# For three of a tile's eight heads, SP fetches the rows of the last pick with plain copies, and POOL's gather for them is left out

## The chip, the cores and the metric

The kernel runs on one core of one Trainium2 chip. A core has engines that run side by side, each with its own instruction stream: TensorE (PE), VectorE (DVE), ScalarE (ACT), GpSimd (POOL) and SyncE (SP), which computes nothing and issues transfers. Engines wait for one another by semaphores. Transfers (DMAs) are issued by an engine and carried out by 16 DMA engines. The metric is the device time of one execution in microseconds (us).

## The reference

A graph layer, then an attention layer whose keys and values are looked up in tables ("product keys"). The input x has 16 sequences of 512 tokens with 128 numbers each. Cut to what matters:

```python
x = x + gnn(layernorm(x), adj)             # two linear layers with batch norms over all tokens
x = x + ffn(layernorm(x))

def ffn(x):                                # 8 heads, 128 keys per half, tables of 8*16384 rows of 128
    q = (x @ Wq) * 128 ** -0.5
    s0, i0 = top_k(half-0 scores, 16);  s1, i1 = top_k(half-1 scores, 16)
    all sums s0[a] + s1[b], with index i0[a] + 128 * i1[b]
    best, pick = top_k(sums, 16);  w = softmax(best)
    k = sum_j w[j] * keys_table[head * 16384 + pick[j]]     # 16 rows per token and head
    v = sum_j w[j] * values_table[head * 16384 + pick[j]]
    out = causal_softmax(q @ k.T) @ v;  return out @ Wo
```

So every token fetches, for each of 8 heads, 16 rows. The host puts the two tables side by side, so that one row of `table` is 256 float32 numbers, 1024 bytes: 128 of the key, 128 of the value. The 8192 tokens make 64 tiles of 128 tokens (4 tiles a sequence).

## The kernel before

The graph layer runs first, some 170 us, and leaves its output on the chip. Then comes the loop over 64 tiles, one token per partition, and in it over 8 heads. A tile and a head are a unit; a unit has 16 picks per token.

**Picking** (DVE, lines 682 to 764). For a unit, DVE finds the 16 best sums of each token and packs their table rows. `pack_and_sort` writes `row_index[:, h, :]` (L756, 16 row numbers per partition) and increments `index_ready`, then makes the weights. This runs four units ahead of their use (`PREP_AHEAD`).

**Gathering** (POOL, L268 to L277). For each unit POOL waits until its indices are there (`index_ready`) and until the unit four places earlier has been combined (`combined`, which starts at 4), because the rows lie in a ring of 4 units (`big`, seen as `rows[partition, slot, pick, 256]`). Then it issues 16 indirect DMAs (L277), one per pick: each brings to every one of the 128 partitions the row that this token picked. They count on three semaphores by group: picks 0 to 7, 8 to 13, and 14 and 15.

**Combining.** DVE takes picks 0 to 7, weighs and adds them (`combine_part`, L769 to L777). PE takes picks 8 to 15 with diagonal weight matrices made by ACT (L368): `combine` at L535, picks 8 to 13 when group 1 is in, 14 and 15 when group 2 is in; then it adds DVE's part (L566) and increments `combined`. Between these PE, ACT and DVE do the attention of the unit before: scores of queries and keys (L545), maximum (L849), exponentials (L409), transposing (L559), values (L570), output (L591).

Each engine goes through a sequence in rounds `c` = 0 to 32: in round `c` unit `c` is combined and unit `c` - 1 attended. The order within a round is written out by hand; what is late holds up the engine that waits for it and all that stands behind it there.

**SP** (L238 to L251) issues, per tile, one load of a tile of x for later (`x_in`, L244, when `x1_stats` says a buffer is free) and one store of the result (L248, when `result_ready` says so), and waits until the store has landed.

The functions that the change touches, with the line numbers of the profile:

Of the kernel before, what the change touches and what calls it, by code (L numbers as in the profile page):

```python
# [20 lines left out]
P = 128  # L21
BATCH, SEQ = 16, 512
TILES = SEQ // P
HEADS = 8
NUM_KEYS = 128
TOPK = 16
# [5 lines left out]
RING = 4  # L32
# [3 lines left out]
SCORES_AHEAD = 5  # L36
NUM_KV = NUM_KEYS * NUM_KEYS
PAD_TILES = 3
GROUPS = [(0, DVE_ROWS), (DVE_ROWS, TOPK - 2), (TOPK - 2, TOPK)]
LOWEST = -3.4028234e38  # L40
MASKED = -3.0e38
# [11 lines left out]
ROW_SHIFT = 16  # L53
ROW_BIAS = 128
LOW_BITS = 15


class Chain:
# [19 lines left out]
def build(nc, x, adj, vecs, w1t, w2t, wqpk_t, keys_t, wq, table, wo, out):  # L78
# [6 lines left out]
    with ExitStack() as ctx:  # L85
        def sb(name, shape, dt=f32):
            return ctx.enter_context(nc.sbuf_tensor(name, shape, dt))

        def sem(name):
            return ctx.enter_context(nc.semaphore(name))  # L90
# [65 lines left out]
        got = sb("got", [P, 2, TOPK])  # L156
        got_row, got_high = sb("got_row", [P, TOPK], i32), sb("got_high", [P, TOPK], i32)
        row_index = sb("row_index", [P, HEADS, TOPK], u32)
        weight = sb("weight", [P, HEADS, TOPK])
        weight_sum = sb("weight_sum", [P, 1])  # L160
        weight_rsum = sb("weight_rsum", [P, HEADS])
# [39 lines left out]
        index_ready, weights_ready, diags_ready = sem("index_ready"), sem("weights_ready"), sem("diags_ready")  # L201
        part_ready = sem("part_ready")
        rows_in = [[sem(f"rows_in{g}_{h}") for h in range(HEADS)] for g in range(len(GROUPS))]
        combined, kv_ready, kq_mm, kq_ready = sem("combined"), sem("kv_ready"), sem("kq_mm"), sem("kq_ready")
        sim_ready, max_ready, probs_exp, probs_ready = (
            sem(n) for n in ("sim_ready", "max_ready", "probs_exp", "probs_ready"))
# [3 lines left out]
            sem(n) for n in ("y_done", "result_ready", "result_stored", "out_stored"))  # L210

        dve_own = sem("dve_own")
        dve_gate, pool_gate = sem("dve_gate"), sem("pool_gate")

        block = ctx.enter_context(nc.Block())

# [1 line left out]
        @block.sync  # L218
        def _(sp):
            sp.dma_start(adj_sb, adj.rearrange("(m p) n -> p m n", p=P)).then_inc(adj_in, 16)  # L220
            sp.dma_start(vec_sb[:, :], vecs).then_inc(small_in, 16)
            sp.dma_start(w1_sb[:, :], w1t).then_inc(small_in, 16)
            sp.dma_start(w2_sb[:, :, :], w2t).then_inc(small_in, 16)
            with sp.Fori(0, BATCH // 2) as b2_:
                for j in range(2):
                    n = b2_ * 2 + j

                    sp.wait_ge(x_norm_made, n + 1)
                    sp.dma_start(x_batch[:, j, :].rearrange("p (m d) -> p m d", m=TILES),
                                 x_tiles[bass.ds(n * TILES, TILES)].rearrange("m p d -> p m d")  # L230
                                 ).then_inc(x_batch_in[j], 16)
            sp.dma_start(wq_sb[:, :], wq).then_inc(attn_w_in, 16)
            sp.dma_start(wo_sb[:, :, :], wo).then_inc(attn_w_in, 16)
            for j in range(2):
                sp.dma_start(x_in[:, j, :], x_tiles[j]).then_inc(x_in_ready[j], 16)
            sp.wait_ge(x1_stats, 1)
            sp.dma_start(x_in[:, 0, :], x_tiles[2]).then_inc(x_in_ready[0], 16)
            with sp.Fori(0, BATCH) as b:  # L238
                for ti in range(TILES):
                    t = b * TILES + ti  # L240

                    sp.wait_ge(x1_stats, t + 2)
                    j = (ti + 1) % 2
                    sp.dma_start(x_in[:, j, :], x_tiles[bass.ds(t + 3, 1)].rearrange("a p d -> p (a d)")  # L244
                                 ).then_inc(x_in_ready[j], 16)

                    sp.wait_ge(result_ready, t + 2)
                    sp.dma_start(out_tiles[bass.ds(t, 1)].rearrange("a p d -> p (a d)"), result[:, ti % 2, :]  # L248
                                 ).then_inc(out_stored, 16)
                    sp.wait_ge(out_stored, t * 16 + 16)  # L250
                    sp.sem_inc(result_stored, 1)  # L251
            for j in range(2):
                sp.wait_ge(x_in_ready[j], 16 * len(range(j, BATCH * TILES + PAD_TILES, 2)))


        @block.gpsimd
        def _(pool):
            pool.memset(ident[:, :], 0.0).then_inc(consts_made, 1)
            pool.memset(causal[:, :], 0.0).then_inc(mask_made, 1)
            pool.wait_ge(consts_made, 1)  # L260
            pool.affine_select(out=ident[:, :], in_=ident[:, :], compare_op=ALU.not_equal, fill=1.0, base=0,
                               pattern=[[-1, P]], channel_multiplier=1).then_inc(consts_made, 1)
            pool.wait_ge(mask_made, 1)

            pool.affine_select(out=causal[:, :], in_=causal[:, :], compare_op=ALU.is_ge, fill=MASKED, base=0,
                               pattern=[[-1, P]], channel_multiplier=1).then_inc(mask_made, 1)
            pool.memset(gnn_out[:, BATCH * TILES * P:], 0.0).then_inc(memsets_made, 1)
            with pool.Fori(0, BATCH * TILES) as t:  # L268
                for h in range(HEADS):
                    s = t * HEADS + h  # L270
                    pool.wait_ge(index_ready, s + 1)  # L271
                    pool.sem_inc(pool_gate, 1)  # L272
                    pool.wait_ge(combined, s + 1)
                    pool.sem_inc(pool_gate, 1)  # L274
                    for g, (first, last) in enumerate(GROUPS):
                        for k in range(first, last):
                            pool.indirect_dma_start(  # L277
                                out=rows[:, h % RING, k, :], out_offset=None, in_=table,
                                in_offset=bass.IndirectOffsetOnAxis(ap=row_index[:, h, k:k + 1], axis=0)
                            ).then_inc(rows_in[g][h], 16)  # L280
# [161 lines left out]
        def _(pe):  # L442
# [71 lines left out]
            def score(u, h, j):  # L514
                mm(ps_scores[:, 0:2 * NUM_KEYS], x2_t[:, j, :],  # L515
                   fold[:, h, :, :].rearrange("p s k -> p (s k)"), start=True, stop=True).then_inc(scores_mm, 1)

            make_fold()
            pe.wait_ge(memsets_made, 3)
            pe.wait_ge(consts_made, 2)  # L520
# [6 lines left out]
            for u in range(SCORES_AHEAD):  # L527
                if u > 0:
                    pe.wait_ge(scores_ready, u)
                score(u, u, 0)  # L530
            pe.wait_ge(attn_w_in, 32)

            def combine(c, first, last):
# [4 lines left out]
            with pe.Fori(0, BATCH) as b:  # L538
                for c in range(UNITS + 1):
# [3 lines left out]
                    if c > 0:  # L543
                        pe.wait_ge(kq_ready, s)
                        mm(ps_sim[:, 0:(tp + 1) * P], q_t[:, jp, :], k_store[:, hp, 0:(tp + 1) * P],  # L545
                           start=True, stop=True).then_inc(sim_ready, 1)
                    if c < UNITS:
                        pe.wait_ge(diags_ready, s + 1)
                        pe.wait_ge(rows_in[1][h], (b * TILES + ti + 1) * (16 * (GROUPS[1][1] - GROUPS[1][0])))
                        combine(c, 0, 3)  # L550
                        if h == 1:
                            front_turn_y(b * TILES + ti + 1)
                        if h == 2:
                            front_turn_x2(b * TILES + ti + 1)
                        combine(c, 3, PE_ROWS - 2)
# [4 lines left out]
                                                       ident[:, :])  # L560
                        last.then_inc(probs_turned, 1)
                    if c < UNITS:
                        pe.wait_ge(rows_in[2][h], (b * TILES + ti + 1) * (16 * (GROUPS[2][1] - GROUPS[2][0])))
                        combine(c, PE_ROWS - 2, PE_ROWS)
                        pe.wait_ge(part_ready, s + 1)
                        mm(ps_kv[:, 0:2 * P], ident[:, :], kv_part[:, :], start=False, stop=True).then_inc(combined, 1)  # L566
                    if c > 0:
# [29 lines left out]
        def _(dve):  # L597
# [134 lines left out]
            def pack_and_sort(u, h):  # L732
# [15 lines left out]
                for p in range(2):  # L748
# [6 lines left out]
                own.wait()  # L755
                v.tensor_scalar(row_index[:, h, :], got_row[:, :], float(h * NUM_KV - ROW_BIAS), None,  # L756
                                ALU.add).then_inc(index_ready, 1)
                own.add(v.scalar_tensor_tensor(out=weight[:, h, :].bitcast(i32), in0=got[:, 1, :].bitcast(i32),
                                               scalar=(1 << LOW_BITS) - 1, in1=got_high[:, :],
                                               op0=ALU.bitwise_and, op1=ALU.bitwise_or))  # L760
# [1 line left out]
                own.add(v.reduce_sum(weight_sum[:, :], weight[:, h, :], axis=AX.X))  # L762
                own.wait()
                v.reciprocal(weight_rsum[:, h:h + 1], weight_sum[:, :]).then_inc(weights_ready, 1)

            def combine_part(h):

# [48 lines left out]
            for u in range(PREP_AHEAD):  # L816
                pick_halves(u, u % 2)
                pick_sums(u)
                pack_and_sort(u, u)
            dve.wait_ge(mask_made, 2)  # L820
            own.restart()

            with dve.Fori(0, BATCH) as b:
                for c in range(UNITS + 1):
# [19 lines left out]
                    if c > 0:  # L844
# [3 lines left out]
                        own.wait()  # L848
                        v.tensor_reduce(neg_max[:, jp:jp + 1], ps_sim[:, 0:(tp + 1) * P], AX.X, ALU.max,  # L849
                                        negate=True).then_inc(max_ready, 1)  # L850
                    if c < UNITS:
                        if h == 1:
                            if c > HEADS:
# [53 lines left out]
```

## Time and profile before

| What | us |
|---|---|
| median of 3 runs shown (10472.41 to 10474.22) | 10473.16 |
| the profiled execution | 10455.13 |
| its span, first to last instruction | 10453.3 |

| Engine | busy us | share of the span |
|---|---|---|
| PE | 4985.2 | 48% |
| DVE | 6468.3 | 62% |
| ACT | 2913.3 | 28% |
| POOL | 7754.5 | 74% |

The span is what the instructions cover; the profiled execution's time lies 1.8 us above it. DMA-issuing instructions of SP are not counted as busy, so SP has no share in the table; a row marked SPq shows them all the same, with their durations. "Issue" is time in which an engine waited for nothing that the profile shows. POOL's share is its gathers, whose spans are rough. Idle time of an engine that nothing waits for costs nothing.

### The profile page before, as it was taken

The page shows a single profiled execution, that of the slowest core. Times are in us where ns is not written, and L with a number is a line of the kernel's source. Part 1 is how long each engine was busy: PE and PEld are TensorE (multiplying, and loading weights), DVE is VectorE, ACT ScalarE, POOL GpSimd, SP SyncE. Part 2 cuts the span into 40 slices and gives each one's busy share as a digit, 9 for nine tenths or more (in the row PEclk, how much of TensorE's full clock was granted, in tenths as well). Part 3 has the DMA queues.
Part 4 walks back from the last instruction along what each step waited for, and adds up shares of the span by engine and source line. Part 5 has one row for each costly group of instructions (what it writes and reads, how often), then busy time and mean ns, then how long its engine had stood idle before and what let it go on. Part 6 is the DMA issues. An engine that isn't in the chain of part 4 may idle for free.

```text
span 10453.3 us, 92679 instructions
## 1 busy us (share of the span) xinstructions
PE 4985.2 (48%) x18140; PEld 3750.2 (36%) x18140; DVE 6468.3 (62%) x31083; ACT 2913.3 (28%) x9670; POOL 7754.5 (74%) x8201
## 2 busy tenths in 40 slices
PE   6444454544444444444444444445444444444444
PEld 3333333333333333333333333333333333333333
DVE  6665665666666666666666666566666665666666
ACT  3222222222222222222222222222222222222222
POOL 2777777777777777777777777777777777777776
PEclk8676666766767667676766767667676676766667
DMA  2333333333333333333333333333333333333333
GB/s 61 106 106 107 106 106 106 106 107 106 107 106 106 107 106 106 106 106 106 106 106 106 107 106 106 106 106 107 106 106 107 106 106 106 106 107 106 106 106 99
DMA packets 422512, 1096.62 MB, mean 105 GB/s; under 512 B 133680, under 2 KB 158896, under 8 KB 421808
## 3 DMA queue, kind: packets, MB, share of 16 engines
q0 software_dynamic: 393216, 1074.27, 35.8%
q1 hardware_dynamic: 28560, 15.15, 0.5%
q8 instruction: 175, 2.87, 0.1%
q14 instruction: 401, 3.28, 0.1%
q10 hardware_dynamic: 160, 1.05, 0.0%
HBM read 1085.74 MB, written 4.19 MB: 104 GB/s over the span
## 4 chain that ended last, share of the span: by engine, by line
POOL 71%; issue 23%; PE 3%; DMA 1%; DVE 0%; POOLq 0%; ACT 0%; DVEq 0%; ACTq 0%
POOL big L277 71%; PE bank L535 2%; DMA big<-table,row_index 1%; PE bank L475 0%; PE bank L502 0%; PE bank L566 0%; PE bank L486 0%; POOLq L271 0%; PE bank L559 0%; DMA keys_sb<-keys_t 0%; POOLq L274 0%; POOLq L272 0%; PE bank L449 0%; ACT big L325 0%; PE bank L457 0%
## 5 line engine op out<-in xcount | busy, mean ns | idle before, releaser
L277 POOL DMA_INDIRECT big<-table,row_index x8192 | 7753.3, 946 | 2678.0 <-issue 2665.2
L535 PE MATMUL bank<-big,diags 128*128 128x256 f32 x8192 | 3140.5, 550 | 4785.4 <-DMA big<-table,row_index 4771.9
L535 PEld LDWEIGHTS bank<-big,diags 128*128 128x128 f32 x8192 | 2250.2, 289 | 5497.8 <-issue 4463.2
L421 ACT ACTIVATE probs_t<-bank 128x512 f32<-128x512 f32 (+3 forms) x512 | 223.7, 437 | 5422.8 <-PE bank L559 5420.3
L772 DVE SCALAR_TENSOR_TENSOR bank<-big,weight,bank 128x256 f32<-128x256 f32 x3072 | 1504.6, 490 | 108.0
L368 ACT ACTIVATE diags<-ident,weight 128x128 f32<-128x128 f32 x4104 | 1349.5, 391 | 39.9 <-issue 39.9
L737 DVE SCALAR_TENSOR_TENSOR code<-sum_exp,picked 128x54 int32<-128x54 int32 x516 | 112.3, 218 | 1475.0 <-ACT sum_exp L364 1467.9
L769 DVE TENSOR_SCALAR bank<-big,weight 128x256 f32<-128x256 f32 x512 | 247.0, 482 | 817.1 <-DMA big<-table,row_index 762.2
L545 PE MATMUL bank<-k_store,q_t 128*128 128x512 f32 (+3 forms) x1024 | 422.4, 496 | 160.9 <-ACT q_t L437 159.8
L670 DVE TENSOR_TENSOR x<-bank,x_in 128x128 f32<-128x128 f32 x65 | 18.9, 291 | 759.9 <-PE bank L508 759.9
L409 ACT ACTIVATE probs<-bank,neg_max 128x512 f32<-128x512 f32 (+3 forms) x512 | 269.7, 527 | 628.1 <-DVE neg_max L849 628.1
L570 PEld LDWEIGHTS bank<-probs_t,v_store 128*128 128x128 f32 x2560 | 405.1, 210 | 49.3 <-ACT probs_t L421 16.1
L570 PE MATMUL bank<-probs_t,v_store 128*128 128x128 f32 x2560 | 406.0, 294 | 11.0 <-ACT probs_t L421 11.0
L559 PE MATMUL bank<-ident,probs 128*128 128x128 f32 x1280 | 269.4, 316 | 268.7 <-DVE probs L841 268.6
L559 PEld LDWEIGHTS bank<-ident,probs 128*128 128x128 f32 x1280 | 200.3, 170 | 372.5 <-DVE probs L841 314.2
L566 PE MATMUL bank<-kv_part,ident 128*128 128x256 f32 x1024 | 333.7, 410 | 0.0
L515 PE MATMUL bank<-fold,x_t 128*128 128x256 f32 x1034 | 326.1, 399 | 13.4 <-ACT scores L359 13.1
L846 DVE TENSOR_TENSOR bank<-bank,causal 128x128 f32<-128x128 f32 x512 | 152.8, 298 | 284.7 <-PE bank L545 279.6
L714 DVE TENSOR_TENSOR cand<-top 128x16 f32<-128x16 f32 (+3 forms) x2580 | 282.2, 176 | 17.7
L694 DVE FIND_INDEX8 top_i<-top,scores 128x8 uint32<-128x128 f32 x1032 | 281.2, 285 | 0.0
L700 DVE FIND_INDEX8 top_i<-top,rest 128x8 uint32<-128x128 f32 x1032 | 281.2, 284 | 0.0
L692 DVE MATCH_REPLACE8 rest<-top,scores 128x128 f32<-128x128 f32 x1032 | 276.9, 276 | 0.0
(120 smaller groups left out, 7283.6 us busy)
## 6 DMA issues: line engine op xcount, KB each, us to landing
big<-table,row_index POOLq DMA_INDIRECT x8192, 2.7
x_in<-x SPq DMA_DIRECT2D x67, 64.0 KB, 2.2
v_store<-x SPq DMA_DIRECT2D x16, 256.0 KB, 2.8
out<-result SPq DMA_DIRECT2D x64, 64.0 KB, 1.9
k_store<-adj SPq DMA_DIRECT2D x1, 1024.0 KB, 10.6
diags<-wqpk_t ACTq DMA_DIRECT2D x1, 512.0 KB, 7.6
keys_sb<-keys_t ACTq DMA_DIRECT2D x1, 512.0 KB, 9.7
wq_sb<-wq SPq DMA_DIRECT2D x1, 512.0 KB, 4.2
```

Source lines behind the costliest of these rows:

```text
L277: pool.indirect_dma_start(out=rows[:, h % RING, k, :], out_offset=None, in_=table, in_offset=bass.IndirectOffsetOnAxis(ap=row_index[:, h, ...
L368: one = act.activation(diags[:, j, k, :], ident[:, :], ACT.Copy, scale=weight[:, h, DVE_ROWS + k:DVE_ROWS + k + 1])
L515: mm(ps_scores[:, 0:2 * NUM_KEYS], x2_t[:, j, :], fold[:, h, :, :].rearrange("p s k -> p (s k)"), start=True, stop=True).then_inc(scores_m ...
L535: mm(ps_kv[:, 0:2 * P], diags[:, c % 2, k, :], rows[:, (c % HEADS) % RING, DVE_ROWS + k, :], start=(k == 0), stop=False)
L545: mm(ps_sim[:, 0:(tp + 1) * P], q_t[:, jp, :], k_store[:, hp, 0:(tp + 1) * P], start=True, stop=True).then_inc(sim_ready, 1)
L559: last = nc.tensor.transpose(ps_probs_t[:, m * P:(m + 1) * P], probs[:, m * P:(m + 1) * P], ident[:, :])
L566: mm(ps_kv[:, 0:2 * P], ident[:, :], kv_part[:, :], start=False, stop=True).then_inc(combined, 1)
L570: last = mm(ps_att[:, 0:P], v_store[:, hp, m, :], probs_t[:, m * P:(m + 1) * P], start=(m == 0), stop=(m == tp))
L694: own.add(v.max_index(top_i[:, p, 0:8], top[:, 0, p, 0:8], sc[:, p, :]))
L700: own.add(v.max_index(top_i[:, p, 8:16], top[:, 0, p, 8:16], rest[:, p, :]))
L714: own.add(v.tensor_tensor(out=cand[:, :, at:at + n * m].rearrange("p q (i j) -> p q i j", i=n), in0=top[:, :, 0, i0:i0 + n].unsqueeze(3).t ...
L772: own.add(v.scalar_tensor_tensor(out=ps_part[:, 0:2 * P], in0=rows[:, r, k, :], scalar=weight[:, h, k:k + 1], in1=ps_part[:, 0:2 * P], op0 ...
```

## The change

For heads 1, 4 and 7 (`SP_HEADS`, which are also `LATE_HEADS`) POOL leaves out the gather of pick 15 (`LATE`). Its 128 rows, one per partition, are fetched by SP, with 128 DMAs of one row each (`fetch_rows`).

For that the row numbers must get from a column of 128 partitions into SP's registers. DVE multiplies the column of pick 15 into byte addresses (`late_column`, right behind `row_index`); PE turns the column into one row of 128 numbers, in a free stretch of the bank of the scores (`turn_late_index`, behind the product of queries and keys of the next round); DVE copies that row to the memory of partition 0 (`copy_late_index`, behind the maximum of that round) and increments `late_index_ready`. SP waits for that and for `combined`, as POOL does, then loads 16 addresses at a time into registers and issues 16 copies, eight times over. PE waits for all 128 copies of a unit ahead of its last product, and clears their semaphore. SP's store and its load of x_in now stand at fixed places between the fetches: the store of the tile before behind the fetch of head 1, the load behind that of head 4. SP's loop is over pairs of tiles, with the first and the last tile written out.

```diff
+SP_HEADS = (1, 4, 7)
+LATE_HEADS = SP_HEADS
+LATE = TOPK - 1
+LATE_LOAD = 16
+ROW_BYTES = 4 * 2 * P
...
+def late_count(t, h):
+
+    return t * len(LATE_HEADS) + LATE_HEADS.index(h) + 1
...
+        def fetch_rows(eng, h, first, count):
+
+            for p0 in range(first, first + count, LATE_LOAD):
+                _, at = nc.values_load_multi_w_load_instructions(
+                    late_index[:, LATE_HEADS.index(h), p0:p0 + LATE_LOAD], engines=[eng.engine],
+                    min_val=0, max_val=(HEADS * NUM_KV - 1) * ROW_BYTES,
+                    skip_runtime_bounds_check_because="an index is h * NUM_KV plus two positions below NUM_KEYS")
+                for i in range(LATE_LOAD):
+                    p = p0 + i
+                    eng.dma_start(rows[p:p + 1, h % RING, LATE, :].bitcast(mybir.dt.uint8),
+                                  table_bytes[bass.ds(at[i], ROW_BYTES)].unsqueeze(0)).then_inc(late_rows_in[h], 16)
...
+            def fetch_late_rows(t, h):
+                if h not in SP_HEADS:
+                    return
+                sp.wait_ge(late_index_ready, late_count(t, h))
+                sp.sem_inc(sp_gate, 1)
+                sp.wait_ge(combined, t * HEADS + h + 1)
+                sp.sem_inc(sp_gate, 1)
+                fetch_rows(sp, h, 0, P)
+
+            def store_result(t, half):
+                sp.wait_ge(result_ready, t + 2)
+                sp.dma_start(out_tiles[bass.ds(t, 1)].rearrange("a p d -> p (a d)"), result[:, half, :]
+                             ).then_inc(out_stored, 16)
+
+            def result_landed(t):
+                sp.wait_ge(out_stored, t * 16 + 16)
+                sp.sem_inc(result_stored, 1)
+
+            def load_x_in(t, j):
+                sp.wait_ge(x1_stats, t + 2)
+                sp.dma_start(x_in[:, j, :], x_tiles[bass.ds(t + 3, 1)].rearrange("a p d -> p (a d)")
+                             ).then_inc(x_in_ready[j], 16)
+
+            def one_tile(t, i):
+                for h in range(HEADS):
+                    fetch_late_rows(t, h)
+                    if h == 1:
+                        store_result(t - 1, i)
+                    if h == 4:
+                        result_landed(t - 1)
+                        load_x_in(t, i)
+
+            for h in range(HEADS):
+                fetch_late_rows(0, h)
+                if h == 4:
+                    load_x_in(0, 1)
...
-                        for k in range(first, last):
+                        for k in range(first, last - (last == TOPK and h in LATE_HEADS)):
...
+            def turn_late_index(t, h):
+                if h in LATE_HEADS:
+                    pe.wait_ge(late_column_made, late_count(t, h))
+                    nc.tensor.transpose(ps_late, late_column[:, :], ident[:, :]).then_inc(late_turned, 1)
...
+                        turn_late_index(b * TILES + (c + PREP_AHEAD - 1) // HEADS, (c + PREP_AHEAD - 1) % HEADS)
...
-                        pe.wait_ge(rows_in[2][h], (b * TILES + ti + 1) * (16 * (GROUPS[2][1] - GROUPS[2][0])))
-                        combine(c, PE_ROWS - 2, PE_ROWS)
+                        gathers = GROUPS[2][1] - GROUPS[2][0] - (h in LATE_HEADS)
+                        pe.wait_ge(rows_in[2][h], (b * TILES + ti + 1) * (16 * gathers))
+                        combine(c, PE_ROWS - 2, PE_ROWS - 2 + gathers)
+                        if h in LATE_HEADS:
+                            pe.wait_ge(late_rows_in[h], 16 * P)
+                            pe.sem_clear(late_rows_in[h])
+                            combine(c, PE_ROWS - 1, PE_ROWS)
...
+                    v.tensor_scalar(late_column[:, :], got_row[:, LATE:LATE + 1], float(ROW_BYTES),
+                                    float((h * NUM_KV - ROW_BIAS) * ROW_BYTES), ALU.mult,
+                                    ALU.add).then_inc(late_column_made, 1)
...
+            def copy_late_index(t, h):
+                if h in LATE_HEADS:
+                    dve.wait_ge(late_turned, late_count(t, h))
+                    v.tensor_copy(late_index[:, LATE_HEADS.index(h), :], ps_late).then_inc(late_index_ready, 1)
...
+                        copy_late_index(b * TILES + (c + PREP_AHEAD - 1) // HEADS, (c + PREP_AHEAD - 1) % HEADS)
```

On POOL nothing else moves: the 16 gathers of these three heads become 15.

On SP, one tile of the loop before (the second of a sequence) is:

```order
L244 ISA [waits out_stored,x1_stats]
L244 DMA x_in<-x 128x128
L248 ISA [waits result_ready]
L248 DMA out<-result 128x128
L250 ISA
```

Now, in the first tile of the loop's body, this stands from the end of head 4's fetch into the fetch of head 7 (`big` is the ring of rows, `late_index` the addresses in partition 0):

```order
L282 ISA
L286 REGISTER_ALU [waits out_stored]
L287 ISA [waits x1_stats]
L287 DMA x_in<-x 128x128
L270 REGISTER_ALU
L272 REGISTER_ALU [waits late_index_ready]
L235 TENSOR_LOAD late_index [waits combined]
L241 DMA big<-table 1x1024 x16
L235 TENSOR_LOAD late_index
L241 DMA big<-table 1x1024 x16
```

The last two rows come seven times in all, and such a fetch three times in a tile; the store and the load of x, which had SP for themselves, have moved to between the fetches.

On PE, the round of head 4 in a sequence's first tile, before (`bank1` gathers the combined rows):

```order
L545 MATMUL bank3<-k_store,q_t 128x128 [waits kq_ready]
L535 MATMUL bank1<-big,diags 128x256 [waits rows_in1_4,diags_ready]
L535 MATMUL bank1<-big,diags 128x256 x5
L559 MATMUL bank4<-ident,probs 128x128 [waits probs_ready]
L535 MATMUL bank1<-big,diags 128x256 [waits rows_in2_4]
L535 MATMUL bank1<-big,diags 128x256
L566 MATMUL bank1<-kv_part,ident 128x256 [waits part_ready]
```

and now:

```order
L610 MATMUL bank3<-k_store,q_t 128x128 [waits kq_ready]
L578 REGISTER_ALU
L579 MATMUL bank0<-ident,late_column 1x128 [waits late_column_made]
L600 MATMUL bank1<-big,diags 128x256 [waits rows_in1_4,diags_ready]
L600 MATMUL bank1<-big,diags 128x256 x5
L625 MATMUL bank4<-ident,probs 128x128 [waits probs_ready]
L600 MATMUL bank1<-big,diags 128x256 [waits rows_in2_4]
L634 ISA [waits late_rows_in4]
L600 MATMUL bank1<-big,diags 128x256
L637 MATMUL bank1<-kv_part,ident 128x256 [waits part_ready]
```

The turning of the column of a later unit (head 7) stands behind the product of queries and keys, and ahead of the last product of the round stands the wait for SP's copies (`late_rows_in4`).

## Rows read from the trace of the kernel before

**Rows 1.** The page: busy time, chain of waits, costliest group.

```profile
PE 4985.2 (48%) x18140; PEld 3750.2 (36%) x18140; DVE 6468.3 (62%) x31083; ACT 2913.3 (28%) x9670; POOL 7754.5 (74%) x8201
...
POOL 71%; issue 23%; PE 3%; DMA 1%; DVE 0%; POOLq 0%; ACT 0%; DVEq 0%; ACTq 0%
...
L277 POOL DMA_INDIRECT big<-table,row_index x8192 | 7753.3, 946 | 2678.0 <-issue 2665.2
```

**Rows 2.** The view of line 277: ns min/median/max, start us; waits us, times.

```profile
L277 POOL DMA_INDIRECT big<-table,row_index x8192: 942/946/1197, 184.8 to 10432.2; - x200
...
  issue: 2665.2, 8150
  PE bank L566: 12.8, 42
...
DMA to landing us min/median/max: 2.6/2.7/4.8
```

**Rows 3.** POOL's timeline: start us, us, instruction, idle before it.

```profile
5001.19 0.95 POOL L277 DMA_INDIRECT big<-table,row_index  x1 [0.30 <-issue]
5002.44 0.95 POOL L277 DMA_INDIRECT big<-table,row_index  x1 [0.30 <-issue]
```

**Rows 4.** A window of 160 us: busy us and instructions of each engine.

```profile
5000.00:5160.00 160.00, 76.39 (x287) 58.22 (x287) 100.02 (x478) 43.91 (x147) 121.10 (x128) 0.70 0.37 106
```

**Rows 5.** The list of waits: us in total, times, longest.

```profile
PE bank L535 <- DMA big<-table,row_index: 4771.9, 511, 12.0
...
DVE bank L769 <- DMA big<-table,row_index: 762.2, 363, 3.9
```

**Rows 6.** The view of line 244 (SP, load of x_in).

```profile
L244 SPq FUSED_REGOPS  x64: 46/51/51, 228.1 to 10316.7; - x64
L244 SPq MOVE x_in<-x x64: 29/29/29, 228.2 to 10316.8; - x64
L244 SPq DMA_DIRECT2D x_in<-x x64: 337/338/348, 228.3 to 10316.9; - x64
...
DMA to landing us min/median/max: 2.0/2.2/2.5
```

**Rows 7.** The view of line 248 (SP, store).

```profile
L248 SPq MOVE out<-result x64: 29/29/29, 374.0 to 10317.3; - x64
L248 SPq DMA_DIRECT2D out<-result x64: 350/351/354, 374.1 to 10451.1; - x64
L248 SPq FUSED_REGOPS  x48: 37/43/51, 374.0 to 10304.0; - x48
```

**Rows 8.** The view of line 229 (SP, four bursts a partition).

```profile
L229 SPq DMA_DIRECT2D v_store<-x x16: 372/373/394, 3.5 to 107.1; - x16
```

**Rows 9.** The view of line 235 (SP, two loads in a row).

```profile
L235 SPq DMA_DIRECT2D x_in<-x x2: 432/432/432, 108.6 to 109.1; - x2
```

**Rows 10.** SP's timeline around these two.

```profile
108.11 0.42 SPq L233 DMA_DIRECT2D wo_sb<-wo  x1
108.58 0.91 SPq L235 DMA_DIRECT2D x_in<-x  x2
```

**Rows 11.** The view of line 232 (SP, 4096 bytes a partition).

```profile
L232 SPq DMA_DIRECT2D wq_sb<-wq x1: 351/351/351, 107.7 to 107.7; - x1
```

**Rows 12.** The view of line 756 (DVE, row numbers).

```profile
L756 DVE TENSOR_SCALAR row_index<-got_row x516: 174/175/402, 183.5 to 10441.3; 128x16 uint32<-128x16 int32 x172
```

**Rows 13.** The view of line 512 (PE, a 128-column transpose).

```profile
L512 PE MATMUL bank<-ident,x x65: 273/421/477, 173.8 to 10335.3; 128*128 128x128 f32 x65
```

**Rows 14.** The page's DMA queues: packets, MB, share of 16 engines.

```profile
q0 software_dynamic: 393216, 1074.27, 35.8%
q1 hardware_dynamic: 28560, 15.15, 0.5%
```

More of the change, by code:

```diff
@@ L158, in build @@
         row_index = sb("row_index", [P, HEADS, TOPK], u32)
+        late_column = sb("late_column", [P, 1])
+        late_index = sb("late_index", [1, len(LATE_HEADS), P], i32)
         weight = sb("weight", [P, HEADS, TOPK])
@@ L203, in build @@
         rows_in = [[sem(f"rows_in{g}_{h}") for h in range(HEADS)] for g in range(len(GROUPS))]
+        late_column_made, late_turned, late_index_ready = (
+            sem(n) for n in ("late_column_made", "late_turned", "late_index_ready"))
+        late_rows_in = {h: sem(f"late_rows_in{h}") for h in LATE_HEADS}
         combined, kv_ready, kq_mm, kq_ready = sem("combined"), sem("kv_ready"), sem("kq_mm"), sem("kq_ready")
@@ L212, in build @@
         dve_own = sem("dve_own")
-        dve_gate, pool_gate = sem("dve_gate"), sem("pool_gate")
+        dve_gate, pool_gate, sp_gate = sem("dve_gate"), sem("pool_gate"), sem("sp_gate")
+        table_bytes = table.rearrange("a b -> (a b)").bitcast(mybir.dt.uint8)
+        ps_late = bank[0][0:1, 2 * NUM_KEYS:2 * NUM_KEYS + P]
+        def fetch_rows(eng, h, first, count):
[8 more added lines that the diff above has]
+                                  table_bytes[bass.ds(at[i], ROW_BYTES)].unsqueeze(0)).then_inc(late_rows_in[h], 16)
         block = ctx.enter_context(nc.Block())
@@ L237, in _ @@
             sp.dma_start(x_in[:, 0, :], x_tiles[2]).then_inc(x_in_ready[0], 16)
[L238 to L251, printed above, removed]
+            def fetch_late_rows(t, h):
[6 more added lines that the diff above has]
+                fetch_rows(sp, h, 0, P)
@@ new lines, in one_tile @@
+            def one_tile(t, i):
[10 more added lines that the diff above has]
+                    load_x_in(0, 1)
+            with sp.Fori(0, (BATCH * TILES - 2) // 2) as t2:
+                for i in range(2):
+                    one_tile(t2 * 2 + 1 + i, i)
@@ L252, in _ @@
+            t = BATCH * TILES - 1
+            one_tile(t, 0)
+            store_result(t, 1)
+            result_landed(t)
             for j in range(2):
@@ L530, in _ @@
                 score(u, u, 0)
+            for u in range(PREP_AHEAD):
+                turn_late_index(0, u)
             pe.wait_ge(attn_w_in, 32)
@@ L764, in pack_and_sort @@
                 v.reciprocal(weight_rsum[:, h:h + 1], weight_sum[:, :]).then_inc(weights_ready, 1)
+            def copy_late_index(t, h):
+                if h in LATE_HEADS:
+                    dve.wait_ge(late_turned, late_count(t, h))
+                    v.tensor_copy(late_index[:, LATE_HEADS.index(h), :], ps_late).then_inc(late_index_ready, 1)
             def combine_part(h):
@@ L819, in _ @@
                 pack_and_sort(u, u)
+                copy_late_index(0, u)
             dve.wait_ge(mask_made, 2)
```

## Prediction

> **What bounds the kernel now.** I read the page first: its chain of waits and its table of groups. The chain is 71% POOL and 23% "issue", with 3% of PE, and one line, L277, carries it: 8192 gathers that are busy 7753.3 us and have 2665.2 us of "issue" ahead of them [rows 1]. Then the view of that line: the gathers start at 184.8 us, the last one at 10432.2 us, a gather is never shorter than 942 ns, and of the idle time before them only 12.8 us in 42 places is a wait for another engine [rows 2]. So POOL issues one gather after the other from the first to the last: (10432.2 - 184.8) / 8191 = 1.2511 us each, which the timeline shows as starts 1.25 us apart, 0.95 busy and 0.30 between [rows 3]. A tile has 8 x 16 = 128 of them, 128 x 1.2511 = 160.1 us; a window of 160 us holds 128 [rows 4]. The other engines have air there: DVE is busy 100.0 of 160 us, PE 76.4, ACT 43.9 [rows 4], and the list of waits says what they wait for: PE 4771.9 us for gathered rows, DVE 762.2 us [rows 5]. The span is 184.8 us before the first gather, 10248 us of gathers and 20 us behind the last. Whoever takes gathers from POOL takes 1.25 us for each off the time, until something else is late.
>
> **What the change removes.** Three gathers of a tile, one each for heads 1, 4 and 7: 3 x 64 = 192 gathers, 192 x 1.2511 = 240.2 us. POOL then needs 125 x 1.2511 = 156.4 us a tile. The rest keep their price: each is an instruction of its own, and all cost alike.
>
> **What it adds on SP, the term that decides.** For each of these heads SP does 8 register loads (16 addresses each) and 128 copies; a tile has 24 loads and 384 copies. SP does nearly nothing before, so all this is free as long as it fits into 156.4 us a tile, and it replaces POOL as the bound if it doesn't.
>
> A copy, first what rows show. SP's register-addressed load of x_in is a move of 29 ns and a DMA instruction of 337 to 348 ns [rows 6]; the store takes 350 to 354 [rows 7]; the load of four bursts of 512 bytes a partition 372 to 394 [rows 8]; two static loads behind one another 432 each [rows 9], 0.91 us for both, so about 0.05 us lies between two instructions [rows 10]. All of these cover 128 partitions. Bytes hardly matter: 512 a partition cost 337, 4096 cost 351 [rows 6, 11]. A third dimension costs some 35 ns. So SP's time goes into laying out the copy, not into data. The new copies lay out one row: one partition, one run of 1024 bytes, and no row shows such a one. Its bounds are a plain register instruction, 29 ns, and the copy over 128 partitions, 337 ns alone and 432 behind another [rows 6, 9]. The nearest row by kind is the 337, but that one lays out 128 runs; I take the middle of 29 and 337, 180 ns. With the move and two gaps (0.029 + 0.10) a copy is 0.309 us, and 384 make 118.7 us a tile.
>
> The Trainium skill speaks to this: its page DMA: Bandwidth & Descriptors, section "Why a DMA increments its semaphore by 16 and not by 1", says that a transfer is split over as many of the 16 DMA engines as divide its outermost dimension, and that the issuing sequencer itself adds the increments of the engines that take no part. By that rule a copy of one row runs on one DMA engine where those in the rows run on 16. No run here shows what SP saves by it.
>
> A register load is not in the trace either. Below, it is one register instruction, 0.03 us; above, a round trip to memory such as SP sees for its x_in loads, 2.0 to 2.5 us from issue to landing [rows 6]. I take the middle again, 1.1 us: 24 x 1.1 = 26.4 us. Two old DMAs, their register instructions, and the waits and gate increments of three heads (17 to 51 ns and a gap each) are about 2 us. SP's sum: 118.7 + 26.4 + 2 = 147 us a tile, under POOL's 156.4. The cover ends where a copy's DMA instruction takes (156.4 - 28.4) / 384 - 0.129 = 0.204 us; at (160.1 - 28.4) / 384 - 0.129 = 0.214 the whole gain is gone. This is a narrow margin over a wide unknown, and it sets the range.
>
> **Does SP get to work in time?** It now waits for the turned index and for `combined`, which frees the ring slot; queued behind these waits are SP's own later copies, the store and the x_in load. The late rows of unit u can be fetched once unit u-4 is combined and its index is turned, at the head of round u-3. They are wanted at the end of round u; the slack is three rounds of 156.4 / 8 = 19.5 us, 58.6 us. One fetch takes 147 / 3 = 49 us. From head 7 to the next head 1 are only two units, 39 us, so that fetch starts 10 us late, just inside the slack. The store now stands behind head 1's fetch, and its buffer is wanted again two tiles later; x_in stands behind head 4's fetch and is wanted more than a tile later. I cost both at nothing; if that cover went, they would come late by at most one fetch, 49 us, of the 156 that they have.
>
> **Small parts.** DVE gets a 128x1 column op and a copy of one partition per late head, both near the 175 ns of its 128x16 ops [rows 12]: 3 x 0.35 = 1 us a tile. PE gets three 128-column transposes of 0.42 us [rows 13]. Both lie inside idle time (60 and 84 us a tile). DVE's new wait is for PE's transpose, which stands right behind the product that DVE has just waited for: under 0.5 us; queued behind it is DVE's part of the combination, which waits for rows anyway. DMA traffic is the same 1 KB a row. The gathers' queue holds the 16 engines for 35.8%; SP's own 28560 packets cost 0.5% of 16 x 10453 us, 29 ns each [rows 14]. Twice that for a kilobyte, 384 of them on one engine, is 23 us of 156. The tail stays 20 us: the last fetch starts three rounds ahead.
>
> **Sum.** The span becomes 184.8 + 8000 x 1.2511 + 20 = 10213 us. The profiled execution was 10455 us over a span of 10453, so 10215 after, 0.977 of it; the runs shown have a median of 10473, and 0.977 of that is 10233 us.
>
> **Rivals.**
> (A) The forecast: POOL stays the bound, 10233 us, between 10205 and 10290 (some rounds late behind a fetch).
> (B) SP's copy costs what the trace shows for 128 partitions. Then 337 ns and gaps are 0.466 us, 384 are 179 us, SP needs 179 + 28.4 = 207 us a tile and sets the pace: 64 x 207 + 205 = 13.5 ms. If the loads cost next to nothing it is 181 us, 11.8 ms; with 432 ns a copy it is 244 us, 15.8 ms. For it: every row of a DMA on SP lies between 337 and 432 ns. Against it: none of them is a single run. It decides from 0.214 us up.
> (C) The register loads decide. If each costs a round trip of 2.2 us, 24 are 53 us, SP has 118.7 + 53 + 2 = 174 us a tile, 11.3 ms. For it: the copies behind need the values, so nothing covers the load. Against it: a whole round trip per load is the most that a row allows.
> The Trainium skill's page Runtime: NRT & Kernel Launch, section "Instruction fetch mechanics", puts register loads at about 200 ns a register even in bulk; as an estimate that is 16 x 0.2 = 3.2 us a load, 77 us a tile, 198 us in all, which is 12.9 ms. No run here shows it.
> (D) No gain although SP keeps up, because rounds are paced by something other than POOL's count: 10473 us. The 42 waits of 12.8 us in all [rows 2] leave little for it.
>
> **Chances and range.** What a measurement of this kernel can tell from no change is about 0.2%, 21 us. A has 0.53, B 0.28, C 0.14, and D together with an SP that lands between 156 and 161 us a tile 0.05. So faster by more than that 0.53, within it 0.05, slower 0.42. A's own range is 10205 to 10290. For eight in ten the range must take in most of C and the cheap end of B: 10200 to 12700 us leaves out the dear part of B, near 0.18.
>
> **What will show it.** Right: POOL's gathers still 1.25 us apart through the span with 125 in a tile, SP's copies under 0.2 us each, SP idle at its wait for the index between fetches, and PE's wait for late rows rare. B shows as copies of 0.34 us or more back to back with no waits on SP, POOL idle before its gathers with PE as releaser, and a chain of waits that runs over SP; C as loads of 2 us or more in the same place; D as POOL idle while SP waits too. I would be wrong in the sign if a copy with its move takes over 0.34 us at the load's price taken here.

## The result: no gain, a trace slower

The changed kernel takes 10488.7 us (median of 20 runs) beside 10473.2 us before; the ratio is 1.0014, 95% interval 1.0008 to 1.0021. The forecast was 10233. POOL did lose its 192 gathers, and experiment 1 shows that they were worth what was forecast; SP's fetching turned out to need almost exactly as long a tile as POOL had needed before.

The page of the changed kernel, its chain of waits and the costliest group (compare [rows 1]):

```profile
span 10488.5 us, 145425 instructions
...
SPq 79%; issue 19%; PE 1%; DVE 0%; ACT 0%; DMA 0%; DVEq 0%; ACTq 0%
SPq L241 61%; SPq L235 18%; PE bank L533 0%; PE bank L560 0%; SPq L278 0%; SPq L287 0%; PE bank L544 0%; DMA keys_sb<-keys_t 0%; PE bank L507 0%; DMA big<-table 0%; ACT big L383 0%; PE bank L515 0%; DVE h_stats L719 0%; SPq L272 0%; SPq L270 0%
...
L335 POOL DMA_INDIRECT big<-table,row_index x8000 | 7590.4, 949 | 2835.2 <-issue 2555.5
```

The chain was 71% POOL; now it is 79% SP, and POOL is not on it. 61% of the span are the one-row copies (L241), 18% the register loads (L235). The page counts no busy time for SP, so only the chain says who took POOL's place.

The views of SP's two lines (count: ns min/median/max, first and last start in us), and all that SP waited for (us in total, times, longest):

```profile
L241 SPq MOVE big<-table x24576: 29/29/42, 197.9 to 10470.0; - x200
L241 SPq DMA_DIRECT2D big<-table x24576: 224/227/357, 198.0 to 10470.1; - x200
```

```profile
L235 SPq TENSOR_LOAD <-late_index x1536: 1131/1230/1418, 196.7 to 10463.9; - x192
```

```profile
SPq L258 <- DVE v_store L708: 95.2, 14, 27.5
SPq L266 <- DVE t_mv L745: 62.8, 1, 62.8
SPq L271 <- DVE late_index L845: 21.2, 1, 21.2
SPq L278 <- DVE result L915: 16.1, 1, 16.1
SPq L283 <- DMA out<-result: 1.2, 1, 1.2
```

The first two lines lie ahead of the loop. Of the last three, the wait for `late_index` lies ahead of the first load of addresses, and the other two lie behind the last copy. From its first load to its last copy SP issues without a pause, (10470.1 - 196.7) / 64 = 160.5 us a tile. POOL's 125 gathers are 156.4, and POOL's 128 before were 160.1. The timeline of SP within a tile (start us, length us, line, copies; the view ends at 5200, in the middle of its last row, so that row's 190 copies are not a whole number of fetches):

```profile
5065.69 0.39 SPq L278 DMA_DIRECT2D out<-result  x1
5067.64 51.18 SPq L241 DMA_DIRECT2D big<-table  x128
5119.18 0.36 SPq L287 DMA_DIRECT2D x_in<-x  x1
5121.10 79.14 SPq L241 DMA_DIRECT2D big<-table  x190
```

From the first copy of one fetch to that of the next are 53.5 us. Seven loads lie within the 51.18 us; taking them out at 1.23 us and a gap, a copy comes every (51.18 - 7 x 1.27) / 128 = 0.330 us.

Who pays for it, in the view of POOL's line and the list of waits (us, times; and longest):

```profile
L335 POOL DMA_INDIRECT big<-table,row_index x8000: 941/948/1209, 186.8 to 10426.5; - x196
its engine sat idle before it (us, times) until:
  issue: 2555.5, 7771
  PE bank L637: 232.0, 73
  DVE row_index L827: 47.6, 156
```

```profile
PE bank L600 <- DMA big<-table: 3127.1, 192, 28.1
```

PE waits 192 times, once for every late unit, 16 us on average, for SP's rows. POOL still does a gather every 1.25 us while it runs, but 73 times it stands before a ring slot that PE has not released, 232.0 us in all ([rows 2]: 12.8). The sum by POOL's rows: its busy time fell by 162.9 us (7753.3 to 7590.4) and its issue by 109.7; its waits for PE rose by 219.2, and the 47.6 for DVE are new. So the last gather ends only 5.8 us earlier, and behind it stand some 61 us in place of 20, because SP is still fetching (its last copy is issued at 10470.1). That leaves the profiled span 35 us longer. By the medians it is 15.5 us (10488.7 against 10473.2), because the profiled execution of the kernel before, 10455 us, lay 18 us under its own median and that of the changed kernel did not.

### The profile page after: what moved, and what is told of

Its sections match the earlier page's. It is cut to its first block, busy times and chain, and to the rows that moved or that the text cites. A ratio compares the mean times of both kernels' runs of the same rounds, so it can differ in the third digit from the quotient of the medians.

```text
span 10488.5 us, 145425 instructions
## 1 busy us (share of the span) xinstructions
PE 4991.1 (48%) x18333; PEld 3712.2 (35%) x18333; DVE 6501.6 (62%) x31469; ACT 2971.7 (28%) x9670; POOL 7591.6 (72%) x8009
## 4 chain that ended last, share of the span: by engine, by line
SPq 79%; issue 19%; PE 1%; DVE 0%; ACT 0%; DMA 0%; DVEq 0%; ACTq 0%
SPq L241 61%; SPq L235 18%; PE bank L533 0%; PE bank L560 0%; SPq L278 0%; SPq L287 0%; PE bank L544 0%; DMA keys_sb<-keys_t 0%; PE bank L507 0%; DMA big<-table 0%; ACT big L383 0%; PE bank L515 0%; DVE h_stats L719 0%; SPq L272 0%; SPq L270 0%
## 5 line engine op out<-in xcount | busy, mean ns | idle before, releaser
L335 POOL DMA_INDIRECT big<-table,row_index x8000 | 7590.4, 949 | 2835.2 <-issue 2555.5
L600 PE MATMUL bank<-big,diags 128*128 128x256 f32 x8192 | 2579.1, 463 | 3230.7 <-DMA big<-table 3127.1
L600 PEld LDWEIGHTS bank<-big,diags 128*128 128x128 f32 x8192 | 1840.1, 238 | 3709.2 <-issue 3430.1
L485 ACT ACTIVATE k_now<-bank,weight_rsum 128x128 f32<-128x128 f32 x512 | 181.7, 355 | 2760.3 <-PE bank L637 2760.3
L422 ACT ACTIVATE sum_exp<-cand,neg_best 128x54 f32<-128x54 f32 x516 | 175.6, 340 | 1540.8 <-DVE neg_best L793 1538.2
L641 PEld LDWEIGHTS bank<-probs_t,v_store 128*128 128x128 f32 x2560 | 560.9, 283 | 86.0 <-ACT probs_t L479 16.3
L641 PE MATMUL bank<-probs_t,v_store 128*128 128x128 f32 x2560 | 545.4, 365 | 11.0 <-ACT probs_t L479 11.0
L655 PE MATMUL bank<-ident,k_now 128*128 128x128 f32 x512 | 190.8, 373 | 709.4 <-ACT v_store L486 709.4
L637 PE MATMUL bank<-kv_part,ident 128*128 128x256 f32 x1024 | 465.5, 551 | 0.0
L573 PE MATMUL bank<-fold,x_t 128*128 128x256 f32 x1034 | 412.2, 490 | 13.5 <-ACT scores L417 13.1
L637 PEld LDWEIGHTS bank<-kv_part,ident 128*128 128x128 f32 x1024 | 298.1, 291 | 71.1
```

Source lines behind the costliest of these rows:

```text
L335: pool.indirect_dma_start(out=rows[:, h % RING, k, :], out_offset=None, in_=table, in_offset=bass.IndirectOffsetOnAxis(ap=row_index[:, h, ...
L573: mm(ps_scores[:, 0:2 * NUM_KEYS], x2_t[:, j, :], fold[:, h, :, :].rearrange("p s k -> p (s k)"), start=True, stop=True).then_inc(scores_m ...
L600: mm(ps_kv[:, 0:2 * P], diags[:, c % 2, k, :], rows[:, (c % HEADS) % RING, DVE_ROWS + k, :], start=(k == 0), stop=False)
L641: last = mm(ps_att[:, 0:P], v_store[:, hp, m, :], probs_t[:, m * P:(m + 1) * P], start=(m == 0), stop=(m == tp))
```

## The experiments

The theory (S): SP's issuing is one stream of work without a gap, and the time is the larger of POOL's 1.251 us a gather and SP's sum. Its rivals: (R) the new steps in the rounds (turning the column, waiting for late rows) cost the time, whatever SP's rate; (E) the delivery of so many one-row copies sets the pace, not their issue.

**1. Leave the late rows out altogether.** In SP's `fetch_late_rows` and in PE's round:

```diff
-                fetch_rows(sp, h, 0, P)
...
-                        if h in LATE_HEADS:
-                            pe.wait_ge(late_rows_in[h], 16 * P)
-                            pe.sem_clear(late_rows_in[h])
-                            combine(c, PE_ROWS - 1, PE_ROWS)
```

> Left out: pick 15 of heads 1, 4 and 7 altogether; POOL does not gather it, SP does not fetch it, PE does not add it. The column, its turning and SP's waits stay. This is what the missing gathers are worth with nothing in their place. Theory S (SP's issuing time is the bound of the changed kernel, 160.5 us a tile against POOL's 156.4): POOL is the bound again with 125 gathers of 1.251 us, ratio to before 0.977, about 10233 us. Rival R (the new steps in the rounds, turning the column and the added waits, cost the time, not SP's copies): hardly better than the changed kernel, 1.000 or more. Rival P (POOL was never paid by the gather): 1.000.

Measured: 10235.3 us, ratio 0.9774 (0.9757 to 0.9790). POOL's row on the page:

```profile
L334 POOL DMA_INDIRECT big<-table,row_index x8000 | 7572.0, 946 | 2618.6 <-issue 2615.8
```

A gather is 946 ns, as before, and all but 2.8 us of POOL's idle time is issue again. The value of the gathers is as forecast, and the turned column with its waits costs nothing that shows. R falls as far as these steps go, and so does P.

**2. The same copies from fixed addresses.**

```diff
-            for p0 in range(first, first + count, LATE_LOAD):
-                _, at = nc.values_load_multi_w_load_instructions(...)
...
+            for p in range(first, first + count):
+                eng.dma_start(rows[p:p + 1, h % RING, LATE, :].bitcast(mybir.dt.uint8),
+                              table_bytes[p * ROW_BYTES:(p + 1) * ROW_BYTES].unsqueeze(0)).then_inc(late_rows_in[h], 16)
```

> The same 384 copies a tile, but from fixed rows of the table (row p for partition p), so without register loads and without the move ahead of each copy; the values fetched are the wrong rows. Theory S: SP needs 384 x about 0.264 = 101 us a tile, under POOL's 156.4, so the whole gain arrives: ratio 0.977, about 10233 us, SP waiting some 55 us a tile. Rival E (the copies' delivery sets the pace, all of them as one-row copies through the DMA side): as many copies land as before, so about as slow as the changed kernel, 1.001. Rival R: better only as far as a fetch gets shorter, between 0.99 and 1.00.

Measured: 10236.7 us, 0.9775 (0.9759 to 0.9791), as without any rows. SP's view, its waits and a fetch in its timeline:

```profile
L235 SPq DMA_DIRECT2D big<-table x24576: 219/248/414, 195.8 to 10170.3; - x200
```

```profile
SPq L265 <- DVE late_index L839: 1411.5, 100, 21.2
SPq L272 <- DVE result L909: 1108.5, 64, 46.4
```

```profile
5067.19 38.41 SPq L235 DMA_DIRECT2D big<-table  x128
```

As many copies of the same size land, in a shorter time, and SP now waits some 2500 us in the loop. So delivering that many copies was not the bound, which speaks against E; but they read the same 128 rows of the table each time, and only experiment 3, with the true addresses, rules E out. A copy takes 38.41 / 128 = 0.300 us without the move, and a tile's 384 are 115 us, more than the 101 expected (the instruction itself is 0.248 us here, not 0.228); it is enough all the same. This run took loads and moves out together, so it says that SP's sum decides, not which part of it.

**3. Load 32 addresses at a time.**

```diff
-LATE_LOAD = 16
+LATE_LOAD = 32
```

> The changed kernel with 32 addresses loaded at a time: 4 register loads a fetch for 8, 12 a tile for 24; the result is the full one. Theory S, if a load costs a fixed 1.23 us: SP saves 12 x 1.27 = 15 us a tile, 145 us, POOL is the bound, 0.977, about 10233 us. Theory S, if a load costs by the register (1.23 / 16 = 0.077 us each): SP saves only the gaps, under 1 us a tile, 159.9 us, about 0.998, 10450 us. Rival E: no change, 1.001.

Measured: 10238.1 us, 0.9776 (0.9760 to 0.9793), with the full result: one number changed, and the gain arrives. Neither price in the expectation was right, though. The views:

```profile
L235 SPq TENSOR_LOAD <-late_index x768: 2023/2123/2357, 195.0 to 10168.6; - x192
```

```profile
L241 SPq DMA_DIRECT2D big<-table x24576: 224/225/373, 197.2 to 10181.3; - x200
```

```profile
POOL 73%; issue 24%; PE 2%; POOLq 0%; DVE 0%; DMA 0%; ACT 0%; DVEq 0%; ACTq 0%
...
L335 POOL DMA_INDIRECT big<-table,row_index x8000 | 7572.9, 947 | 2621.9 <-issue 2619.8
```

A load of 32 is 2.123 us where one of 16 is 1.230: 24 x 1.27 - 12 x 2.16 = 4.6 us a tile saved, not 15 and not under 1. From the first to the last copy SP needs (10181.3 - 197.2) / 64 = 156.0 us a tile, 0.3 of it waiting for the index (22.2 us in 18 waits); POOL needs 156.4. It fits by less than a microsecond, and the chain of waits is POOL's again. As many one-row copies as in the changed kernel, from the same addresses, now land in less time, so E is out. This version beats both kernels.

**4. Two late heads for three.**

```diff
-SP_HEADS = (1, 4, 7)
+SP_HEADS = (1, 5)
```

> The changed kernel with two late heads, 1 and 5, for three: 126 gathers and 256 copies a tile. Theory S: SP needs about 107 us a tile, POOL 126 x 1.2511 = 157.6, POOL is the bound: ratio 0.985, about 10312 us, and SP waits some 50 us a tile for the index. Rival R: the time stays near that of before, 0.995 to 1.002, since each late head still has all its steps.

Measured: 10315.0 us, 0.9849 (0.9832 to 0.9865), 3 us beside the sum. SP waits for the index 128 times, once a fetch, and for x's buffer and the result as well:

```profile
SPq L271 <- DVE late_index L845: 1935.0, 128, 21.2
SPq L287 <- DVE t_mv L745: 812.5, 63, 17.8
SPq L278 <- DVE result L915: 380.4, 49, 64.5
```

The index alone is 30 us a tile, all of SP's waits in the loop some 49, which leaves about 108 us of issuing.

Every late head has all its steps, and the gain of its gather arrives whole. R is out.

**5 and 6. Make SP's sum larger: loads of 8, and four late heads.**

```diff
-LATE_LOAD = 16
+LATE_LOAD = 8
```

> The changed kernel with 8 addresses loaded at a time, 48 register loads a tile for 24; the result is the full one. From 1.23 us for 16 and 2.12 for 32 a load is 0.35 us and 0.056 us a register. Theory L, that line holds: a load of 8 takes 0.79 us, SP needs 48 x 0.83 - 24 x 1.27 = 9.3 us a tile more than the changed kernel's 160.5, 170 us, about 11.09 ms, ratio 1.06. If a load were all fixed, 12.4 ms; if all by the register, 10.5 ms.

Measured: 11140 us beside 10455 for the kernel before in the same job, 1.066. This run and those that follow are one execution each; their differences are larger than the 25 us by which executions of one kernel differ in experiments 1 to 4.

```profile
L235 SPq TENSOR_LOAD <-late_index x3072: 683/784/1032, 194.1 to 11116.9; - x192
L241 SPq DMA_DIRECT2D big<-table x24576: 224/225/346, 194.9 to 11120.0; - x200
```

A load of 8, 16 and 32 registers takes 0.784, 1.230 and 2.123 us: 0.34 us and 0.056 a register, on one line. SP's pace is (11120 - 195) / 64 = 170.7 us a tile, against 170 expected.

```diff
-SP_HEADS = (1, 4, 7)
+SP_HEADS = (1, 3, 5, 7)
```

> The changed kernel with four late heads, 1, 3, 5 and 7, for three: 124 gathers on POOL and 512 copies on SP a tile. Theory S: SP sets the pace with 4 x 51.7 for the fetches and some 7 us for the rest, 214 us a tile, about 13.9 ms, ratio 1.33, and SP never waits. Rival R (rounds' latency): 1.00 to 1.05, with SP waiting.

Measured: 13834 us, 1.323.

```profile
L241 SPq DMA_DIRECT2D big<-table x32768: 224/225/352, 196.5 to 13815.2; - x200
```

With one gather less on POOL in each tile the kernel is a third slower, and SP's pace is (13815.2 - 196.5) / 64 = 213 us a tile. Two heads, three and four give about 108 (below POOL's), 160.5 and 213: SP's sum grows by some 53 us a head, and the time is the larger of the two.

**7 to 10. What a copy's price hangs on.** The prediction had to guess the issue of a one-row copy from rows for 128 partitions. Four kernels change the shape of the 384 copies, one instruction each as before; some bytes of a row are left out where its 1024 do not divide, and the rows do not arrive whole or in place.

In place of this copy (its semaphore is left out here):

```diff
-                    eng.dma_start(rows[p:p + 1, h % RING, LATE, :].bitcast(mybir.dt.uint8),
-                                  table_bytes[bass.ds(at[i], ROW_BYTES)].unsqueeze(0))
```

- Experiment 7 (e7): 16 runs of 60 bytes, on one partition, of every 64, on both sides.
- Experiment 8 (e8): 17 runs of 56 bytes, on one partition, of every 60, on both sides.
- Experiment 9 (e9): 16 partitions, 64 bytes in each, from 1024 contiguous bytes.
- Experiment 10 (e10): 17 partitions, 52 bytes in each, from 884 contiguous bytes.

> The changed kernel with each row's copy cut into 16 runs of 60 bytes (of every 64; the last 4 bytes of each are left out), so that it is one instruction still, with 16 runs for one. Measured so far: 0.228 us for one run, 0.337 for 128 partitions. Theory G, SP's price goes by how many DMA engines a copy is spread over (16 here, one with a single run): near 0.337 us a copy, about 200 us a tile, 13.1 ms. Theory H, it goes by the runs: 0.228 + 0.109 x 15/127 = 0.241 us, 165 us a tile, 10.8 ms. Neither: 0.228 and 10.49 ms.

> As with 16 runs, but 17 runs of 56 bytes (of every 60; the rest is left out). By the Trainium skill's page DMA: Bandwidth & Descriptors, section "Why a DMA increments its semaphore by 16 and not by 1", 16 runs are spread over 16 DMA engines and 17, a prime above 16, go to one. Theory G: SP's instruction falls back to about 0.228 us. Theory H: 0.242 us, as with 16. The time may be longer than SP's by the DMA side, if one engine has to take all 17 runs of each copy (6528 small packets a tile); the price is read from the shortest and the median instruction.

> The changed kernel with each of the 384 copies a tile laid over 16 partitions, 64 bytes in each, for one partition and 1024 bytes; as many bytes and instructions, the rows arrive in the wrong places. Cutting a row into 16 or 17 runs on one partition cost 0.538 and 0.564 us an instruction, so neither the engines nor the number of runs explained SP's price. Theory G (engines): 16 of them take part, near 0.337 to 0.37 us, 13.2 to 13.9 ms. Theory H (runs): 0.241 us, 10.8 ms. Theory K (a copy over partitions costs SP the same for any number of them, one of a single run costs less): 0.34 to 0.37 us, as G.

> The same with 17 partitions, 52 bytes in each (884 bytes a copy, the rest of the row is left out), which go to one DMA engine by the packets that 17 runs left. Theory G: back to about 0.228 us, 10.5 ms. Theory H: 0.242 us, 10.8 ms. Theory K: 0.34 to 0.37 us, 13.2 to 13.9 ms.

SP's copies in e7, e8, e9 and e10, each from its own view:

```profile
L241 SPq DMA_DIRECT2D big<-table x24576: 506/538/2007, 198.3 to 17775.8; - x200
```

```profile
L241 SPq DMA_DIRECT2D big<-table x24576: 563/564/766, 198.5 to 19161.1; - x200
```

```profile
L242 SPq DMA_DIRECT2D big<-table x24576: 315/369/2041, 195.8 to 13641.1; - x200
```

```profile
L242 SPq DMA_DIRECT2D big<-table x24576: 226/230/457, 196.4 to 10548.0; - x200
```

The times were 17795, 19182, 13660 and 10568 us, and SP's sum gives them all: the copies at these prices with 0.103 us beside each, 24 loads at the price of their own run and a gap, and 3.3 us, make 274, 296, 209 and 162 us a tile, and from the first copy to the last SP took 275, 296, 210 and 162. How the copies were spread over DMA engines is read from the packets of SP's queue (packets, MB, share of the 16 engines), in the changed kernel, in e9 (e7 has the same count) and in e10 (e8 too):

```profile
q1 hardware_dynamic: 77712, 40.42, 1.5%
```

```profile
q1 hardware_dynamic: 814992, 41.89, 3.6%
```

```profile
q1 hardware_dynamic: 470928, 36.98, 3.3%
```

Against the 28560 of [rows 14], 24576 copies added 2 packets each for one run; 32 each for 16 pieces; 18 each for 17. These counts fit one packet a piece, and one more for every DMA engine that takes part: 1 + 1, 16 + 16, 17 + 1. No row names the engines themselves.

For copies over partitions theory G holds, by this reading, and H and K fall: 17 partitions on one DMA engine cost SP 0.230 us, what one row costs, and 16 partitions on 16 engines 0.369. So an engine costs about (0.369 - 0.230) / 15 = 0.009 us, an estimate from two points, and bytes and partitions next to nothing. For one partition cut into runs neither theory held: 0.538 and 0.564 us, more than over 16 engines, whether on 16 engines or on one. Why a shape with one partition and several runs is so dear stays open.

## Why the prediction was wrong, point by point

**What bounds the kernel, and what a gather is worth: right.** 192 gathers at 1.2511 us are 240 us; with nothing in their place they gave 238 (experiment 1).

**What would replace the bound, and how: right.** The text named SP's issuing as the term that decides, 156.4 us as the line, and what would show it: copies back to back without waits on SP, POOL idle with PE as releaser, a chain over SP. The changed kernel shows that, with SP's copies at 0.227 us. What did not come about is the price that rival B put on it.

**SP's sum: the step that failed.** It was put at 147 us a tile and is 160.5. By its terms:

- The copies, 118.7 us: a copy's slot was 0.309 us and is 0.330, 126.7 us, 8 more. Within it the instruction was taken at 0.180 and is 0.227, while the move and gaps were taken at 0.129 and come to 0.103. The 0.180 was the middle between 29 and 337 ns (183, rounded), a number that no row stood behind, and the line at which the cover ends was 0.204. The result lies between the two ends; it had no reason to lie in the middle. That line took the 0.129 beside it for granted. By the whole slot it is 0.204 + 0.129 = 0.333 us, and the copy's 0.330 stays just under it.
- The register loads, 26.4 us: 1.1 us was taken and 1.23 and a gap is measured, 30.5 us, 4 more.
- The rest, 2 us, is some 3: 160.5 less 126.7 and 30.5.

All three were low, and their 13 us together exceed a margin of 9.4. No term alone does: with the copies at 126.7 and the others as forecast SP would have needed 155 us, with the loads alone at 30.5 some 151. The sign "a copy with its move takes over 0.34 us", which the text made to hang on its price for a load, was therefore not met, and the gain was gone all the same. The prices of the instruction and of the load were off by a quarter at most. That SP's 160.5 came so close to POOL's old 160.1, and the time so close to the old one, is chance.

**Rival B** was right about what bounds and wrong in size: at 0.337 us a copy it gave 13.5 ms. One row costs a third less than 128 partitions, as the forecast had argued; it is not half. **Rival C** had 2.2 us a load, and a load is 1.23. The figure of the Trainium skill (page Runtime: NRT & Kernel Launch, section "Instruction fetch mechanics", 200 ns a register) does not hold for these loads, which read the on-chip memory: experiments 3 and 5 give 56 ns a register and 0.34 us a load.

**The rule on DMA engines** (the Trainium skill, page DMA: Bandwidth & Descriptors, section "Why a DMA increments its semaphore by 16 and not by 1") agrees with the packets above. The prediction calls what has to be divided the outermost dimension; in the Trainium skill's words it is the "slowest non-size-1 dim". The 1024 bytes of a row did not count as such a dimension here: its copy added 2 packets, not 32. Experiments 9 and 10 put the price beside it that the prediction lacked: 0.14 us for the 15 further engines, 0.23 us that stay.

**"Does SP get to work in time?"** The argument on slack was sound where SP's sum fits: with two heads and with loads of 32 the fetches are in time. It was made with 49 us a fetch; a fetch in the changed kernel is 53.5.

**The chances.** The case that came about, an SP within a few us of 160, was lumped together with rival D at 0.05. By the text's own numbers that was about right: 5 us out of unknowns some 100 us wide. What they bore less well is the 0.53 for the forecast, with a central value only 9 us under the line. The measured time misses the forecast's own 10205 to 10290 by some 200 us; it lies within 10200 to 12700 only because that range was widened for B and C.

## What to carry to other kernels

Work that is moved to an idle engine is free up to the bound's own length and costs its full price from there on: with two heads all of the gain came, with three none, with four the time rose by a third. So the sum of the new stream must be known to a few per cent before the number of heads is chosen, and one short measurement of the two prices in it (a one-row copy, a load) could have settled what no row of the trace did. Where the new stream comes out just over, look for its smallest repeated cost: fewer, larger register loads brought the whole 2.2% here.

## What the runs showed of the hardware that was not expected

- For copies with one run a partition, SP's time to issue goes by the number of DMA engines that the packets point to, 0.230 us for one (17 partitions) and 0.369 for 16 (16 partitions), not by bytes or partitions: the load of a tile of x, 64 KB over 128 partitions, takes 0.368 us in the changed kernel, as much as 1 KB over 16.
- A copy of 16 or 17 runs on a single partition costs 0.54 to 0.56 us, the dearest of all shapes tried.
- The same copies get dearer between SP's fetches: the load of a tile of x takes 368 ns where it took 338 [rows 6], the store 387 where it took 351 [rows 7]. It is the fetching and not the new code: in experiment 1, with that code and no fetches, they take 340 and 351. Why is not shown. In the changed kernel:

```profile
L287 SPq DMA_DIRECT2D x_in<-x x64: 364/368/373, 302.1 to 10417.4; - x64
```

```profile
L278 SPq DMA_DIRECT2D out<-result x64: 386/387/402, 408.0 to 10486.4; - x64
```

- A register load of 16 is no constant either: 1.23 us in the changed kernel and in e10, 0.97 us in e7 and e9, 1.48 us in e8. So 0.34 us and 56 ns a register is the price beside one-row copies; why it changes with the copies stays open. The loads in e9 and e8:

```profile
L235 SPq TENSOR_LOAD <-late_index x1536: 967/972/1175, 194.5 to 13633.1; - x192
L235 SPq TENSOR_LOAD <-late_index x1536: 1137/1483/1659, 197.3 to 19149.6; - x192
```
